# Expert attention: the causal mask written bank by bank, scores over 32 rows, gate products 64 columns wide, and four unread products a group

**Profile.** The page is one execution under the profiler, slowest core; times in us unless marked ns, Lnnn a source line. Parts: engine busy times, 40 slices in busy tenths (PEclk is TensorE's granted clock), DMA queues, the critical chain, the costliest instruction groups (busy, mean ns, idle before and its releaser), DMA issues. The chain is left out here.

```text
span 2784.3 us, 50404 instructions
## 1 busy us (share of the span) xinstructions
PE 2027.4 (73%) x15193; PEld 1554.9 (56%) x15193; DVE 1893.4 (68%) x4687; ACT 1152.8 (41%) x3213; POOL 1030.3 (37%) x880
## 2 busy tenths in 40 slices
PE   5888887999899989989999836776533327666671
PEld 2366766777776777667777624564322216555561
DVE  0088895578989999999998649999588852221223
ACT  2443442455555565555665327877312201000000
POOL 0033331123333333333333322222288864555552
PEclk9956665578889999999999556778655555555555
DMA  9900000000000000000000000000000015444436
GB/s 282 275 1 0 0 0 1 1 1 2 2 0 0 0 0 0 0 0 0 0 0 0 1 0 1 1 1 0 5 23 22 23 45 151 116 115 113 114 88 144
DMA packets 119874, 106.33 MB, mean 38 GB/s; under 512 B 62448, under 2 KB 109680, under 8 KB 118896
## 3 DMA queue, kind: packets, MB, share of 16 engines
q1 hardware_dynamic: 87024, 73.61, 10.0%
q10 hardware_dynamic: 18432, 16.79, 2.0%
q0 software_dynamic: 14336, 14.91, 1.6%
HBM read 78.58 MB, written 26.67 MB: 38 GB/s over the span
## 5 line engine op out<-in xcount | busy, mean ns | idle before, releaser
L975 ACT ACTIVATE arena<-PS 128x384 f32<-128x384 f32 (+3 forms) x384 | 176.2, 480 | 603.4 <-remote 226.6
L634 PE MATMUL PS<-arena 16*96 16x96 f32 x4096 | 270.6, 277 | 96.8 <-ACT PS L975 94.8
L975 ACT ACTIVATE PS<-arena 96x768 f32<-96x768 bf16 x255 | 206.5, 810 | 304.5 <-DVE XR L1499 304.5
L1495 DVE TENSOR_REDUCE XR<-PS 96x4 f32<-96x384 f32 x512 | 260.1, 548 | 103.8 <-PE PS L634 98.8
L634 PEld LDWEIGHTS PS<-arena 16*96 16x96 f32 x4096 | 224.8, 181 | 184.7 <-ACT PS L975 163.9
L1338 POOL DMA_INDIRECT expert_rows<-arena x256 | 245.9, 960 | 207.4 <-DVE arena L1868 135.0
L1858 DVE TENSOR_SCALAR arena<-PS 128x512 f32<-128x512 f32 x64 | 44.3, 692 | 355.4 <-remote 218.8
L1499 DVE TENSOR_TENSOR XR<-PS,XR 96x384 f32<-96x384 f32 x512 | 258.2, 544 | 0.0
L648 PE MATMUL PS<-WP,XR 96*96 96x96 f32 x2048 | 246.3, 271 | 0.0
L1010 ACT ACTIVATE XR<-PS 96x384 f32<-96x384 f32 x512 | 222.2, 478 | 18.0 <-PE PS L648 16.0
L1325 POOL DMA_INDIRECT routed_rows<-XR,SLu x192 | 201.1, 1047 | 74.8 <-issue 70.3
(11 more groups left out here) (304 smaller groups left out, 4682.1 us busy)
## 6 DMA issues: line engine op xcount, KB each, us to landing
arena<-in_x_dram SPq DMA_DIRECT2D x32, 784.0 KB, 9.4
arena<-in_t_experts_dram ACTq DMA_DIRECT2D x128, 128.0 KB
arena<-in_t_experts_dram SPq DMA_DIRECT2D x128, 128.0 KB
routed_rows<-zt SPq DMA_DIRECT2D x16, 528.0 KB, 5.9
arena<-routed_rows SPq DMA_DIRECT2D x64, 132.0 KB
expert_rows<-arena POOLq DMA_INDIRECT x256
WP<-in_t_pack_dram SPq DMA_DIRECT2D x1, 3169.0 KB, 19.9
routed_rows<-XR,SLu POOLq DMA_INDIRECT x192
```

The source lines that it names most:

```text
L634: mm = pe.matmul(PS[0:NTOK, i, e * NTOK:(e + 1) * NTOK], qF[rows, u, e, tokens(b)], kF[rows, u, tokens(b)], start=False, stop=True, skip_g ...
L975: return act.activation(dst, src, ACT.Identity, **kw)
L1495: dve.tensor_reduce(negmax[:, p, i, :], bank(i, NTOK, NE * NTOK) .rearrange("p (e t) -> p e t", e=NE), AX_X, ALU.max, negate=True).then_in ...
```

**Old kernel.**

| what | before |
|---|---|
| median of 3 runs | 2792.14 us (2789.19 to 2805.17) |
| the profiled execution | 2786.15 us, span 2784.3 us |
| mean granted TensorE clock | 0.711 |
| TensorE busy | 2027.4 us, 73% |
| VectorE busy | 1893.4 us, 68% |
| ScalarE busy | 1152.8 us, 41% |
| GpSimd busy | 1030.3 us, 37% |

**Computes.**

```python
q = einsum('bnsd,neod->bneso', sx, wq)          # 4 heads n, 4 experts e, 16 features
k = einsum('bnsd,nod->bnso', sx, wk)
v = einsum('bnsd,nod->bnso', sx, wv)
causal = where(tril(ones((s, s))), 0.0, -inf)
scores = einsum('bnesd,bntd->bnest', q, k) * d ** 0.5 + causal
att = softmax(scores, axis=-1)
qkv = einsum('bnest,bntd->bnesd', att, v)
...
out = transpose(qkv, (0, 1, 3, 2, 4)).reshape(b, nh, s, ne * d)
gs = softmax(einsum('bnsf,nef->bnse', out, gate_w) + gate_b[None, :, None, :], axis=-1)
mixed = einsum('bnsed,bnse->bnsd', out.reshape(b, nh, s, ne, d), gs)
...
```

**Modification.** Four things change. ScalarE writes the mask of bank 0 after the subtraction that reads bank 0, and that of bank 1 after the other, in two copies of 96 x 384 in place of one of 96 x 768. The score matmuls contract over the whole 32-row block. The gate weights of each batch are padded with zero columns to the width of all four batches, so that each of the eight products is 64 columns wide in place of 16 and adds zeros to the other batches' columns; the packed weights grow by 480 columns. Four products of 128 x 256 a group are added whose result nobody reads: two ahead of the transposes of `b_outT(1)`, whose wait for `b_om` moves behind them, and two between `b_fx` and the scores of the second pair.

```diff
--- before.py
+++ after.py
@@ -52,6 +52,7 @@
 FD = (GD // 2) * NTOK
 FH = FD // 2
 WD = NTOK + 1
+FILL = 256
 
 
 def wait(eng, sem, value):
@@ -314,6 +315,8 @@
         Y2g = te("Y2g", [NTOK, B * D])
         zt = sb("zt", [P, 16, ROW])
         wpack = t_in["t_experts"]
+        fill_at = table["a_wo"][1]
+        fill_w, fill_x = WP[:, fill_at:fill_at + P], WP[:, fill_at:fill_at + FILL]
         XD = nc.dram_tensor("routed_rows", (NBLK * SLOT, ROW), F32, kind="Internal").ap()
         YD = nc.dram_tensor("expert_rows", (TRASH + 2 * EB * SLOT, D), F32, kind="Internal").ap()
 
@@ -580,6 +583,17 @@
                                       src[:, q * NTOK:(q + 1) * NTOK], ident[:, :])
                 return mm
 
+            def keep_active(bk, times):
+
+                for _ in range(times):
+                    pe.matmul(bank(bk, P, FILL), fill_w, fill_x, start=True, stop=True)
+
+            def b_between(g, u):
+
+                wait(pe, b_vx, g)
+                wait(pe, b_pad, g)
+                keep_active(F_, 2)
+
             def b_transpose(g, u):
                 pe.wait_ge(ln_xn, NG + g + 1)
                 wait(pe, b_vx, g)
@@ -630,7 +644,7 @@
                     pe.wait_ge(b_mask, k + 1)
                     for e in range(NE):
                         for i in range(2):
-                            rows = slice(32 * (2 * p + i), 32 * (2 * p + i) + DH)
+                            rows = slice(32 * (2 * p + i), 32 * (2 * p + i) + 32)
                             mm = pe.matmul(PS[0:NTOK, i, e * NTOK:(e + 1) * NTOK], qF[rows, u, e, tokens(b)],
                                            kF[rows, u, tokens(b)], start=False, stop=True, skip_group_check=True)
                     mm.then_inc(b_s, 1)
@@ -683,11 +697,12 @@
             def b_outT(k):
 
                 def stage(g, u):
-                    pe.wait_ge(b_om, g * G + 2 * k + 2)
                     if k == 0:
                         pe.wait_ge(b_qk, (min(g + 3, NG) if isinstance(g, int) else g + 3) * NE)
                     else:
                         pe.wait_ge(b_oF, g * 2 + 1)
+                        keep_active(Q_, 2)
+                    pe.wait_ge(b_om, g * G + 2 * k + 2)
                     for c in range(4):
                         mm = pe.transpose(PS[:, Q_, c * NTOK:(c + 1) * NTOK],
                                           OT[:, u, 2 * k + c // 2, (c % 2) * P:(c % 2 + 1) * P], ident[0:NTOK, 0:NTOK])
@@ -700,7 +715,7 @@
                           start=True, stop=True)
                 for b in range(G):
                     for h in range(2):
-                        mm = pe.matmul(PS[0:NTOK, Q_, b * NM:(b + 1) * NM], OF[:, b * 2 + h, :], f_gw[:, h, :],
+                        mm = pe.matmul(bank(Q_, NTOK, G * NM), OF[:, b * 2 + h, :], f_gw[:, h, b, :],
                                        start=False, stop=True, skip_group_check=True)
                 mm.then_inc(b_gate, 1)
 
@@ -734,7 +749,8 @@
 
             grouped(pe, NG,
                     (5, b_fgates), (2, b_back(1)), (3, b_outT(1)), (1, b_scores(0, 0)), (2, b_turn(3, 1)), (3, b_gates),
-                    (4, b_fx), (1, b_scores(0, 1)), (2, b_attend(2)), (4, b_fc1s), (0, b_transpose), (2, b_back(2)),
+                    (4, b_fx), (0, b_between),
+                    (1, b_scores(0, 1)), (2, b_attend(2)), (4, b_fc1s), (0, b_transpose), (2, b_back(2)),
                     (1, b_turn(0, 0)), (1, b_scores(1, 0)), (0, b_heads), (2, b_attend(3)), (4, b_fc2s), (1, b_turn(0, 1)),
                     (1, b_scores(1, 1)), (0, b_keys), (4, b_yTs), (1, b_turn(1, 0)), (1, b_attend(0)), (1, b_scores(2, 0)),
                     (0, b_query(0)), (2, b_back(3)), (0, b_query(1)), (1, b_turn(1, 1)), (1, b_scores(2, 1)),
@@ -1016,9 +1032,10 @@
                     k = (g * G + b) * 2 + p
                     if isinstance(k, int) and k == 0:
                         return
-                    act.wait_ge(b_sub, 2 * k)
-                    m = cmask[:, :, :].rearrange("p e t -> p (e t)").unsqueeze(1).broadcast_to([NTOK, 2, NE * NTOK])
-                    copy_out(PS[0:NTOK, 0:2, 0:NE * NTOK], m).then_inc(b_mask, 1)
+                    for i in range(2):
+                        act.wait_ge(b_sub, 2 * k - 1 + i)
+                        a = copy_out(bank(i, NTOK, NE * NTOK), cmask[:, :, :].rearrange("p e t -> p (e t)"))
+                    a.then_inc(b_mask, 1)
                 return stage
 
             def b_attendF(b):
@@ -1959,7 +1976,7 @@
     mpe = (at["w_rel"].shape[0] + 1) // 2
     out["hankel"] = at["w_rel"][mpe - NTOK + np.arange(NTOK)[:, None] + np.arange(NTOK)[None, :]]
     hl, wq, wk, wv, fc1, fc2, fg, gw = (np.zeros(sh, np.float32) for sh in (
-        (P, 2, D), (P, 2, NE, P), (P, 2, P), (P, 2, D), (P, 1, P), (P, 1, P), (P, 2, NH), (P, 2, NH * NE)))
+        (P, 2, D), (P, 2, NE, P), (P, 2, P), (P, 2, D), (P, 1, P), (P, 1, P), (P, 2, NH), (P, 2, G, G * NM)))
     for k in range(2):
         hl[64 * k:64 * k + 64, k] = ff["hl_w"].transpose(2, 0, 1).reshape(D, D)
         fg[64 * k:64 * k + 64, k] = ff["fgate_w"].T
@@ -1971,7 +1988,9 @@
             fc1[r, 0, r] = ff["fc1_w"].T
             fc2[r, 0, r] = ff["fc2_w"].T
     for n in range(NH):
-        gw[64 * (n % 2):64 * (n % 2) + 64, n // 2, NE * n:NE * n + NE] = ff["gate_w"][n].T
+        for b in range(G):
+            at = b * NM + NE * n
+            gw[64 * (n % 2):64 * (n % 2) + 64, n // 2, b, at:at + NE] = ff["gate_w"][n].T
     out.update(f_hl=hl, f_wq=wq, f_wk=wk, f_wv=wv, f_gw=gw, f_fc1=fc1, f_fc2=fc2, f_fg=fg, f_hlb=twice(ff["hl_b"].reshape(-1)),
                f_b1=np.tile(ff["fc1_b"], P // DH)[:, None], f_b2=np.tile(ff["fc2_b"], P // DH)[:, None], f_gb=row(ff["gate_b"]))
     out.update(f_lng=np.tile(ff["ln_g"], P // DH)[:, None], f_lnb=np.tile(ff["ln_b"], P // DH)[:, None],
```

**Forecast.** VectorE, busy 271.42 of 300 us in the expert attention, was taken as the bound. 2.3 x 0.8 + 0.2 - 0.3 = 1.75 us a group, times 32, is 56 us: 2792 - 56 = 2736 us, range 2700 to 2785.

**Effect.** Run time went down by 3.0%.

The changed kernel takes 2701.25 us (median, 2687.66 to 2713.71) where the kernel before takes 2785.33 us in the same comparison. The ratio is 0.9697 (0.9664 to 0.9729): 84 us less. The profiled execution has a span of 2705.4 us, with a mean granted TensorE clock of 0.746 where it was 0.711.

The account below looks back on a forecast made before the run.

Parts of the forecast that it names:

- the low stretch: Expert attention, part of each group with TensorE's clock at 0.50: costs 2.3 us a group, counted at 0.8 of that.
- The floor: Expert attention: VectorE's own work limits the gain, to about 80 us less.
- The cost of the unread products: Four 256-column products a group, 0.39 us each, 1.6 us; mostly hidden in waits, so charged 0.3 us a group.
- The mask by bank: Expert attention loop of 3.91 us: mask out about 0.33 us earlier, worth 0.1 to 0.3 us a group.
- The way to the other side: Clock still falls, unread products take twice 1.6 us and delay scores: about 2815 us; chance of slower 0.10.

**Why the prediction was right, and what it mis-sized.**

**The main cause.** The kernel became faster, 2785.33 to 2701.25 us, because TensorE's granted clock no longer falls to 0.50 (1.2 of 2.4 GHz) in each group of the expert attention. From 600 to 1450 us the kernel before spends 170.7 us at the half clock, 6.8 us in every group of 34.13 us; the changed kernel spends none, and a group takes 31.86 us. A smaller part, about 0.5 of these 2.27 us a group, is the mask written bank by bank. The seven variants that were run with parts of the change line up by the time at the half clock in that window (low time); the ratio is to the kernel before, timed beside each:

| kernel | low time, us | median, us | ratio |
|---|---|---|---|
| the change | 0.0 | 2701.25 | 0.9697 |
| the change, mask in one copy | 0.0 | 2718.91 | 0.9739 |
| the change, scores over 16 rows | 41.0 | 2729.17 | 0.976 |
| the change, no unread products | 102.4 | 2731.21 | 0.9765 |
| before, with wide gates alone | 162.2 | 2788.54 | 1.0008 |
| before | 170.7 | 2785.33 | 1 |
| the change, gates 16 columns wide | 206.3 | 2797.82 | 1.0023 |
| the change, scores and gates narrow | 218.0 | 2804.77 | 1.005 |
| before, with the mask by bank alone | 454.0 | 2937.8 | 1.0561 |

Between the first and the last row lie 236.6 us for 454.0 us of low time. That 0.52 is not the price of a low microsecond, as the window leaves low time out at both of its ends. With all of it counted from the first score product to the last, the kernel before takes 1115.0 us, of which 323 at the half clock; the changed one 1028.1 and 66; the one with the mask by bank alone 1241.0 and 689. That is about 0.34 us for each us at the half clock. The groups say the same: 2.27 us more for 6.8 us low, and with the mask by bank alone 44.35 - 31.86 = 12.49 us more for 34.1 us low, a third in either; the first holds the mask's part too, without it 1.79 us are left for 6.8 us, a quarter. VectorE sets the pace at full clock (idle 12.44 of 300 us), so TensorE has slack and not all that it loses at the half clock lengthens the group.

**The forecast of 2736 us, range 2700 to 2785, held the time at its very end.** The median of 2701.25 us lies 1.25 us inside, and four of the ten runs were below 2700 us, so that the range held owes something to luck. The mechanism was the measured one: VectorE is the floor, the low clock makes it wait for scores, and the change takes the low stretch away. VectorE's idle time in 300 us fell from 28.58 to 12.44 us.

**The term that was mis-sized** is the low stretch, in two ways. Within the groups the forecast took 2.3 us as its cost, counted on eight tenths of it and charged 0.3 us for the unread products, 1.54 us net. Measured with the mask still in one copy are 34.13 - 32.34 = 1.79 us a group net, and they lie in the two slots behind the gate products, 10.14 us before and 8.35 us then: at full clock these two take more than twice the 3.91 us of an ordinary one, so the stretch cost less than 2.3 us, but it went in all groups. And the sum left out the filling of the pipeline ahead of the steady groups: 19.4 us, where the half clock ended about 525 us into the execution and not at 571 us. The sum's 1.75 us a group and 56 us in all stand against 2.27 us in the steady groups, 67.1 us over 31 intervals, and 84 us in all.

**The floor** was named as VectorE's own work, about 80 us less. Its own row gives another figure: 3.2 us idle in each of 32 groups are 102 us. The 84 us measured went past the 80 with VectorE still idle in 12.44 of 300 us.

**The cost of the unread products** was estimated at 0.39 us each, 1.6 us a group, nearly all of it in TensorE's waits. That rests on a misread line: the timeline's entry of 0.59 us with 192 columns is one product in two records, and the forecast took it for two products. An unread pair takes 1.06 to 1.13 us at full clock, and the four add 2.2 us a group to TensorE's busy time. They pay for themselves all the same: without them the kernel took 2731.21 us, so they bring in some 20 to 30 us net.

**The mask by bank** was put at 0.1 to 0.3 us a group. At full clock it is worth 0.48 us (32.34 to 31.86 us a group, some 12 to 15 us in all). It is no gain by itself, though: put alone into the kernel before, it made 2937.8 us, 5.6% slower, with half-clock stretches of 34.1 us. A gain of a part may hang on the clock that the other parts hold.

**The part that the forecast passed over** is the width of the gate products. It named the fall "after the narrow gate products", yet priced nothing for their width. With only those back at 16 columns the kernel took 2797.82 us: all of the gain gone. The wide ones cost next to nothing in exchange, 1.57 us a group at full clock and 1.53 us for the narrow ones. Alone in the kernel before they gave 2788.54 us, no difference. The gain belongs to a combination, in which the gates' width is a necessary part.

**The way to the other side** was that the clock falls all the same and the unread products then stand in the way at the half clock, with 2815 us. The change doesn't go there, but the variants with narrow gates do: 2797.82 and 2804.77 us, with the unread products at half clock, 1.97 us for a pair that takes 1.06 to 1.13 us at full clock.

**What stays open:** why the wider gate products keep the clock up (the busy share of TensorE, 1.00 ahead of a fall, doesn't tell; which kinds of product matter was not separated), why an earlier mask alone keeps the clock low for 34 us at a time, and where 7.6 us of the 86.5 us gained by the end of the attention were given back.

**What to carry to other kernels.**

Where TensorE's clock falls at the same place in every turn of a loop, look at what TensorE does just ahead of it, not only for idle time: making cheap products wider with zero columns or rows may cost nothing and, with a few unread products in its waits, hold the clock. Measure such a change as a whole and by undoing one part at a time; a part tried alone can show nothing (wide gates) or the wrong sign (mask by bank). And cost a low stretch by its effect on the engine that sets the pace, here a quarter to a third of a us for each us at the half clock; count the low time over the whole stage for that, and not in a window cut out of it. Where a timeline line holds several records, find out how many of them one product leaves before it is priced.

**What the runs showed of the hardware that was not expected.**

- The clock fell although the profile shows TensorE busy ahead of it: with the gates 16 columns wide its busy share was 1.00 in each of the 3 us ahead of a fall at 1021.9 us. The Trainium skill ("TensorE: Matmul & The Clock Gate", section "HAM oscillation — how this bites in real kernels") ties falls of the clock to idle gaps between TensorE's work; no such gap is in these 3 us, nor in the 2 us ahead of them (2.00 of 2.00 us busy), so that rule does not account for this fall.
- A busy TensorE does not bring the full clock back by itself: with the mask by bank alone it was busy for 33.00 of 33.00 us at 0.50. The Trainium skill ("TensorE: Matmul & The Clock Gate", section "What's actually happening") says that activity releases the throttle; this stretch does not agree, if busy in the profile is the activity that is meant.
- The same few lengths of low stretches come back: 6.8 us in each steady group of the kernel before, mostly 6.8, 10.2, 13.7, 20.5 and 34.1 us in the others.
- Eight gate products (16 records) with 64 moving columns take 1.57 us, with 16 columns 1.53 us: at these widths the columns hardly show in the time. At the half clock it is 2.82 us (the wide gates alone in the kernel before) and 2.74 us (the mask by bank alone).
